# Four graph layers on one core: un-normed rows stored with their norm factors, merged scatters, indirect transfers of 128 rows

**Trace summary.** How to read it: one execution, slowest core, us unless ns; L and a number is a source line. 1 busy time by engine, 2 the same in 40 slices (tenths; PEclk the granted TensorE clock), 3 DMA queues, 4 the chain that set the end, 5 groups by cost and what they waited for, 6 DMA issues and landing times. The chain is left out here.

```text
span 4384.2 us, 89512 instructions
## 1 busy us (share of the span) xinstructions
PE 3237.8 (74%) x17524; PEld 2586.2 (59%) x17524; DVE 3041.4 (69%) x10549; ACT 2653.9 (61%) x6236; POOL 2910.4 (66%) x2826
## 2 busy tenths in 40 slices
PE   4899944444899999788888676767599757730687
PEld 2799942222688888677777555555388744520465
DVE  7788853333555555677777598898777787730898
ACT  0588832222466666799999677788777646630466
POOL 0366648888344334599999988888777557767476
PEclk9999965555899999899999888787799989975899
DMA  2588843333354444898889633333354357753344
GB/s 56 160 236 236 240 110 79 80 80 79 124 164 159 159 163 160 240 292 289 292 287 293 196 89 100 98 100 99 97 127 124 89 158 213 215 140 82 102 132 114
DMA packets 437554, 685.46 MB, mean 156 GB/s; under 512 B 171062, under 2 KB 284588, under 8 KB 437396
## 3 DMA queue, kind: packets, MB, share of 16 engines
q1 hardware_dynamic: 263572, 521.77, 38.8%
q0 software_dynamic: 173824, 162.17, 15.4%
HBM read 352.28 MB, written 339.16 MB: 158 GB/s over the span
## 5 line engine op out<-in xcount | busy, mean ns | idle before, releaser
L1099 POOL TENSOR_TENSOR mlp_r_parts<-mlp_r,mlp_r_parts 128x500 fp32r<-128x500 f32 x200 | 253.1, 1266 | 403.9 <-ACT mlp_r_parts L1085 394.8
L1239 PE MATMUL nodes_xp<-w_self,nodes_x3T 128*125 128x256 f32 x1600 | 416.7, 390 | 67.2 <-DVE nodes_elu L1340 66.3
L793 PE MATMUL gram<-gin_both,gin_am 125*128 125x257 f32 x404 | 206.4, 666 | 266.3 <-DVE gin_both L776 266.2
L1239 PEld LDWEIGHTS nodes_xp<-w_self,nodes_x3T 128*125 128x125 f32 x1600 | 269.2, 188 | 133.0 <-ACT nodes_x3T L1280 58.0
L793 PEld LDWEIGHTS gram<-gin_both,gin_am 125*128 125x128 f32 x404 | 118.5, 323 | 354.1 <-issue 335.4
L179 POOL DMA_INDIRECT by_src<-rank_recs,rank_place x100 | 119.7, 1197 | 294.6 <-DVE rank_recs L514 294.0
L1124 DVE BATCH_NORM_STATS2 mlp_stats<-mlp_y 128x500 f32 (+1 forms) x200 | 136.3, 681 | 254.9 <-ACT mlp_y L1075 254.9
L1038 PE MATMUL mlp_y<-mlp_hT,mlp_w 128*128 128x500 f32 x1200 | 296.7, 396 | 1.8 <-DVE mlp_hT L1118 1.0
L1038 PE MATMUL mlp_y<-mlp_r_parts,mlp_w 128*128 128x500 f32 x1200 | 287.3, 388 | 0.8 <-ACT mlp_y L1075 0.8
L574 PE MATMUL gram<-rank_xc 125*128 125x257 f32 (+1 forms) x1600 | 279.1, 328 | 0.0
L1383 POOL TENSOR_TENSOR nodes_v<-nodes_elu,nodes_x 125x512 f32<-125x512 f32 x200 | 254.1, 1270 | 23.8 <-ACT nodes_x L1273 22.6
(11 more groups left out here) (427 smaller groups left out, 11494.4 us busy)
## 6 DMA issues: line engine op xcount, KB each, us to landing
XX<-mlp_y SPq DMA_DIRECT2D x100, 500.0 KB
nodes_y<-XX SPq DMA_DIRECT2D x100, 500.0 KB
rank_xin<-x SPq DMA_DIRECT2D x100, 448.0 KB
XP<-rank_xc SPq DMA_DIRECT2D x100, 448.0 KB
mlp_h<-XP SPq DMA_DIRECT2D x100, 448.0 KB
nodes_x<-x SPq DMA_DIRECT2D x100, 448.0 KB
XX<-nodes_x SPq DMA_DIRECT2D x100, 448.0 KB
out<-nodes_out SPq DMA_DIRECT2D x100, 448.0 KB
```

The lines of the kernel that those rows point to most:

```text
L793: mm = pe.matmul(gram[:, m, 0:F + 1], am[:, s, 128 * m:128 * m + 128], both[:, s, 0:F + 1], start=False, stop=True, skip_group_check=True)
L1099: pool.tensor_tensor(rp[:, s, 1, m, :], r[:, s, m, :], rp[:, s, 0, m, :], ALU.subtract).then_inc(s_rp, 1)
L1239: pe.matmul(xp[:, b, j, :], x3T[:, s, k, P * j:P * j + P], w_self[:, k, 0:F], start=(k == 0), stop=False)
```

**Timings so far.**

| what | value |
|---|---|
| time, median of 3 (lowest to highest) | 4388.36 us (4388.16 to 4389.57) |
| the profiled execution: its time, its span | 4387.06 us, 4384.2 us |
| busy: TensorE, VectorE, ScalarE, GpSimd | 3237.8, 3041.4, 2653.9, 2910.4 us |
| DMA moved | 685.46 MB, 156 GB/s on average |
| packets of the queue that serves GpSimd's indirect transfers | 173824, 162.17 MB |

**Task.**

```python
x = _layernorm(x + GIN(x, src, dst, edge_weight))    # h = (1+eps) x + sum of w*x[dst] into src; two matmuls with batch norm + relu
x = _layernorm(x + GAT(x, src, dst))                 # per head: h = x @ W; e = exp(-leaky_relu(h[src].a1 + h[dst].a2)); elu(elu(sum e*h[dst] / sum e)) into src
x = _layernorm(x + ATT(x, edge_attr_8, src, dst))    # 8 heads: k[src].q[dst] + bias, softmax per dst, sum of v[src] into dst, @ Wo
x = _layernorm(x + SELF(x, src, dst))                # GAT with self loops: softmax of leaky_relu(a_src[src] + a_dst[dst]), + bias, elu
```

**Change tried.**

- `nodes` no longer makes `x1`. It stores the un-normed `u`, 256 columns, with eight more: column 256 is the factor of the first norm, 257 that of both norms, the rest zero. They go to a new tensor `B` of 3N rows of 264, in its last N rows; the first norm's passes on GpSimd are gone, and the ring of `u` is freed by its store.
- The edge stages gather these rows of 264 and apply the factor where they use a row: in `gat_edges` as a scalar operand in `lows`, `projections` and `residual` (the first two are split, since the columns of one come from the destination's row and those of the other from the source's), in `attention_scores` through the row norm it already does. The mean is taken out by subtracting the column means from the GAT weights, once, in `segments`.
- `gat_edges` writes `x2` and `xp` side by side as one row of 528, in one scatter.
- Every index tile and every tile that is gathered into or scattered from has 128 partitions instead of 125; the three added rows read row 0, or are dropped by their index. Memsets fill them once in each stage.

```diff
@@ segments
+            for meta in env["meta"]:
+                ch.go(dve.memset(meta["node"][:, :], 0.0))
+                ch.go(dve.memset(meta["other"][:, :], 0.0))
+                ch.go(dve.memset(meta["write"][:, :], DROP))
+                ch.go(dve.memset(meta["put"][:, :], DROP))
+            ch.done()
...
+            for k in range(KH):
+                ch.go(dve.scalar_tensor_tensor(out=env["w_gat"][:, k, :], in0=wsum[:, 0, 0:F + 4], scalar=-1.0 / F,
+                                               in1=env["w_gat"][:, k, :], op0=ALU.mult, op1=ALU.add))
...
@@ gin_edges
-                    dram.gather(xd[:, s, :], d["x"], meta["other"][:, at.col], s_d[s])
-                dram.gather(xs[:, s, :], d["x"], meta["node"][:, at.col], s_s[s])
+                    dram.gather(xd_all[:, s, :], d["x"], meta["other"][:, at.col], s_d[s])
+                dram.gather(xs_all[:, s, :], d["x"], meta["node"][:, at.col], s_s[s])
...
@@ nodes
-    x, u = ph.sb("x", [P, 2 * AHEAD, J, F]), ph.sb("u", [P, LONG, J, F])
-    x1 = ph.sb("x1", [P, RING, J, F])
+    x, u = ph.sb("x", [P, 2 * AHEAD, J, F]), ph.sb("u", [P, LONG, J, FA])
...
             def store(at):
-                sp.wait_ge(s_x1, at.count(2 * J, 2 * J))
-                put(x1_v, at, x1, o_1)
+                sp.wait_ge(s_r, at.count(1, 1))
+                put(u_v, at, u, o_1, AHEAD)
...
-                rsqrt(act, ch, r[:, p, :, :], lnq[:, p, :, :], q[:, p, :, :])
+                rsqrt(act, ch, u[:, both_long(at), :, F:F + 2], lnq[:, p, :, :], q[:, p, :, :])
...
-                wait(dve, s_x1, at.count(J, J - J * LONG))
+                wait(dve, o_1[at.slot(LONG) // 2], at.uses(LONG, 32))
                 wait(dve, s_x3, at.count(J, J - J * LONG))
-                dve.tensor_tensor(u[:, at.slot(LONG), :, :], zp[:, b, :, :], x[:, l, :, :], ALU.add).then_inc(s_u, 1)
+                dve.tensor_tensor(u[:, at.slot(LONG), :, 0:F], zp[:, b, :, :], x[:, l, :, :], ALU.add).then_inc(s_u, 1)
...
-            def first(at):
-                s, c = at.slot(RING), at.slot(RING) // 2
-                pool.wait_ge(s_nm, at.uses(PAIR, 2, 2))
-                wait(pool, o_1[c], at.uses(RING, 32))
-                pool.sem_inc(s_hold_p, 1)
-                for j in range(J):
-                    pool.tensor_scalar(x1[:, s, j, :], u[:, at.slot(LONG), j, :], r[:, s, 0, j:j + 1], nm[:, s, 0, j:j + 1],
-                                       ALU.mult, ALU.add).then_inc(s_x1, 1)
...
-            run_stages(pool, [(11, add), (16, outs), (6, first)], tiles, tiles, LONG, LONG)
+            run_stages(pool, [(11, add), (16, outs)], tiles, tiles, LONG, LONG)
@@ gat_edges
-                    dram.gather(xd[:, s, :], env["XX"], meta["other"][:, at.col], s_d[s])
-                dram.gather(xs[:, l, :], env["XX"], meta["node"][:, at.col], s_s[l])
-
-            def put_x2(at):
-                s = at.slot(RING)
+                    single.gather(xd_all[:, l, :], env["B"], fresh_d[:, at.col], s_d[l])
+                single.gather(xs_all[:, l, :], env["B"], fresh_s[:, at.col], s_s[l])
+
+            def put_both(at):
+                l = at.slot(LONG)
                 pool.wait_ge(s_x2, at.count(1, 1))
-                second.scatter(env["XX"], write2[:, at.col], x2[:, s, :], s_w2[s])
-
-            def put_xp(at):
-                s = at.slot(RING)
                 pool.wait_ge(s_xa, at.count(1, 1))
-                dram.scatter(env["XP"], meta["write"][:, at.col], xa[:, s, :], s_w3[s])
-            run_unrolled(pool, [(8, put_x2), (11, put_xp), (0, fetch)], T + 1)
+                double.scatter(env["pairs"], meta["write"][:, at.col], both_all[:, l, :], s_w2[l])
+            run_unrolled(pool, [(11, put_both), (0, fetch)], T + 1, LONG)
...
-                dve.tensor_scalar(low[:, s, :], hp[:, b, 0:HW], 0.0, None, ALU.min).then_inc(s_low, 1)
+                n, l = F + H1, at.slot(LONG)
+                dve.tensor_scalar(low[:, s, 0:n], hp[:, b, 0:n], xd[:, l, F:F + 1], 0.0, ALU.mult, ALU.min).then_inc(s_low, 1)
+                dve.tensor_scalar(low[:, s, n:HW], hp[:, b, n:HW], xs[:, l, F:F + 1], 0.0, ALU.mult, ALU.min).then_inc(s_low, 1)
...
-                dve.scalar_tensor_tensor(out=hg[:, s, :], in0=hp[:, b, 0:HW], scalar=0.0, in1=low[:, s, :],
-                                         op0=ALU.max, op1=ALU.add).then_inc(s_hg, 1)
+                dve.scalar_tensor_tensor(out=hg[:, s, n:HW], in0=hp[:, b, n:HW], scalar=xs[:, l, F:F + 1], in1=low[:, s, n:HW],
+                                         op0=ALU.mult, op1=ALU.max).then_inc(s_hs, 1)
+                dve.scalar_tensor_tensor(out=hg[:, s, 0:n], in0=hp[:, b, 0:n], scalar=xd[:, l, F:F + 1], in1=low[:, s, 0:n],
+                                         op0=ALU.mult, op1=ALU.max).then_inc(s_hg, 1)
...
-                dve.scalar_tensor_tensor(out=u[:, s, :], in0=elu[:, s, :], scalar=-1.0, in1=xs[:, l, :],
-                                         op0=ALU.add, op1=ALU.add).then_inc(s_u, 1)
+                dve.scalar_tensor_tensor(out=u[:, s, :], in0=xs[:, l, 0:F], scalar=xs[:, l, F:F + 1], in1=elu[:, s, :],
+                                         op0=ALU.mult, op1=ALU.add).then_inc(s_u, 1)
@@ attention_scores, attention_sums, self_scores, self_sums, rank: gathers and scatters from tiles of 128 rows, e.g.
-                dram.gather(xd[:, s, :], env["XX"], dst2[:, at.col], s_d[s])
-                dram.gather(xs[:, l, :], env["XX"], src2[:, at.col], s_s[l])
+                dram.gather(xd_all[:, s, :], env["B"], dst2[:, at.col], s_d[s])
+                dram.gather(xs_all[:, l, :], env["B"], src2[:, at.col], s_s[l])
...
@@ graph_net
-            "XP": scratch("XP", [N, FA]), "XX": scratch("XX", [2 * N, F]),
+            "B": scratch("B", [3 * N, FA]),
```

More of the change, by code:

```diff
@@ L159, in end, with rows_of @@
         self.ctx.close()
+def rows_of(tile):
+    return tile[0:P]
 def load_rows(eng, dst, src, sem):
@@ L649, in _ @@
                 ch.step(dve.tensor_copy(meta["emit"][:, :], emit[:, :]))
-                ch.step(dve.tensor_copy(meta["node"][:, 0:T], k))
-                ch.step(dve.tensor_copy(meta["node"][:, T:T + 1], k[:, 0:1]))
-                ch.step(dve.tensor_copy(meta["other"][:, 0:T], r[:, :, 1 - key]))
+                ch.step(dve.tensor_copy(meta["node"][0:P, 0:T], k))
+                ch.step(dve.tensor_copy(meta["node"][0:P, T:T + 1], k[:, 0:1]))
+                ch.step(dve.tensor_copy(meta["other"][0:P, 0:T], r[:, :, 1 - key]))
                 ch.step(dve.tensor_scalar(tmp[:, :], emit[:, :], -float(DROP), float(DROP), ALU.mult, ALU.add))
@@ L666, in _ @@
         def _(pe):
+            for k in range(KH):
+                pe.matmul(wsum[:, 0, 0:F + 4], env["ones"][:, :], env["w_gat"][:, k, :], start=(k == 0), stop=(k == 1))
+            for k in range(KH):
+                mm = pe.matmul(wsum[:, 1, 0:4], env["ones"][:, :], env["w_gat_s"][:, k, :], start=(k == 0), stop=(k == 1))
+            mm.then_inc(s_sum, 1)
             pe.wait_ge(s_n, 2)
@@ L1177, in nodes @@
     aff, w_self = env["affine"], env["w_self"]
-    x_v, x1_v, out_v = (a.rearrange("(c p j) f -> c p j f", p=P, j=4) for a in (d["x"], env["XX"][0:N, :], d["out"]))
+    x_v, u_v, out_v = (a.rearrange("(c p j) f -> c p j f", p=P, j=4) for a in (d["x"], env["B"][2 * N:3 * N, :], d["out"]))
     tiles = 2 * NCH
@@ L1200, in store @@
             def store(at):
-                sp.wait_ge(s_x1, at.count(2 * J, 2 * J))
-                put(x1_v, at, x1, o_1)
+                sp.wait_ge(s_r, at.count(1, 1))
+                put(u_v, at, u, o_1, AHEAD)
             def store_out(at):
                 sp.wait_ge(s_out, at.count(2 * J, 2 * J))
[L1206 to L1210, removed]
+                put(out_v, at, out, o_o, 2)
+            run_stages(sp, [(12, store_out), (6, store), (0, load)], NCH, NCH, unroll=AHEAD)
+            for sem in (*o_1, *o_o):
+                sp.wait_ge(sem, 32 * (NCH // AHEAD if sem in o_1 else NCH // 2))
         @block.tensor
@@ L1314, in stats @@
                     dve.bn_stats(st[:, l, :, :].rearrange("p j n -> p (j n)"),
-                                 rows[:, l, :, :].rearrange("p j f -> p f j")).then_inc(s_st, 1)
+                                 rows[:, l, :, 0:F].rearrange("p j f -> p f j")).then_inc(s_st, 1)
                 return stats
@@ L1329, in means @@
                 dve.wait_ge(s_r, at.uses(PAIR, 1, 1))
-                wait(dve, s_x1, at.count(J, J - J * RING))
                 wait(dve, s_x3, at.count(J, J - J * RING))
-                for k in range(2):
-                    dve.scalar_tensor_tensor(out=nm[:, p, k, :], in0=r[:, p, k, :], scalar=-1.0,
-                                             in1=st[:, both_long(at), :, 1], op0=ALU.mult, op1=ALU.mult).then_inc(s_nm, 1)
+                dve.scalar_tensor_tensor(out=nm[:, p, :], in0=u[:, both_long(at), :, F + 1], scalar=-1.0,
+                                         in1=st[:, both_long(at), :, 1], op0=ALU.mult, op1=ALU.mult).then_inc(s_nm, 1)
```

(68 more changed lines are left out.)

141 lines of the change are left out of this document (88 added, 53 removed).

**Effect.** Change in run time: -2.5%.

| | before | changed | ratio, 95% interval |
|---|---|---|---|
| time, median | 4388.97 us | 4278.59 us | 0.9747 (0.9730 to 0.9764) |
| span of the profiled execution | 4384.2 us | 4270.6 us | |
| GpSimd busy | 2910.4 us | 2283.4 us | |
| VectorE busy | 3041.4 us | 3076.2 us | |
| packets of the indirect transfers' queue | 173824 | 67568 | |

The account below looks back on a forecast made before the run. Only stages whose slowest resource the change touches can move: GpSimd in the node stage, transfer issue in GAT (then VectorE) and the paced stages. 4388 - 40 - 15 - 25 + 4 = 4312 us, range 4215 to 4390.

Parts of the forecast that it names:

- The 128 rows: Stages paced by indirect-transfer issue: some 600 issues, each 0.04 us cheaper with 128 rows than with 125, saving 25 us.
- The attention scores: Counted with the sparse sums and the last stage's fetch as paced by some 600 transfer issues, sharing the 25 us gain.
- `nodes`: Node stage: GpSimd limits and loses two 556 ns passes a tile; at most 66 us can go, 40 us counted.
- GAT: GAT stage: one of four transfers goes, VectorE then limits; a 6.3 us tile becomes 6.1 to 6.2, gaining 15 us.
- Preparation: Ahead of the edge stages: longer preparation gives back 4 us.
- The strongest way to slower: Paced stages: 128 rows cost 0.2 us more to issue, 120 us over 600, ending near 4450 us; slower overall 0.12.

**Why the total came out near the forecast while its terms did not.**

The measured gain of 110 us has one main cause: GpSimd issues an indirect transfer of 128 rows in 0.95 to 1.09 us in most groups, where one of 125 rows took 1.20 to 1.31, and three stages are paced by those issues. (One gather in GAT stayed at 1.22 us.) With the 128 rows alone, put into the kernel before, the time was 4255 us; with everything of the change except the 128 rows it was 4419 us; the kernel before took 4391 us beside them. The forecast was 4312 us, and the time of 4279 lies inside its range of 4215 to 4390, but by errors that cancel, which is luck.

- **The 128 rows, counted at 25 us: the step that was most mis-sized.** It put 0.04 us on each of 600 issues, from the spread of the 125-row transfers among themselves, where the rows could show nothing on 128. The saving was 0.13 to 0.30 us an issue, by group: 63 us in the sparse sums, 27 in the last layer's fetch, and 28 in the attention sums, a stage that the forecast had not counted at all. The row count matters by how it divides. The counts whose largest divisor up to 16 is 14, 15 or 16 (126, 120, 112 and 128 rows) took 945 to 1097 ns in the median, with no order among them; 125 rows, with 5, took 1187; 127 rows, with 1, took 2543. The Trainium skill's page "DMA: Bandwidth & Descriptors" ("Why a DMA increments its semaphore by 16 and not by 1", paragraph "How many engines") states that a DMA is spread over the largest number of engines up to 16 that divides the outer dimension of both its sides. The issue times here agree in so far as the two counts with small divisors are the dear ones, 1187 ns at 125 rows and 2543 ns at 127; over how many engines a transfer went no run here shows. The packets of the transfers' queue fell from 173824 to 67568 for about the same bytes.
- **The attention scores were named among the stages paced by issue; that failed.** Their gather's issue fell from 1211 to 949 ns, and the stage took 365.6 us with the 128 rows alone, as before (365.5). The gathers themselves took only 5 us less, 300 us from the first start to the last instead of 305, and the filling of spare rows behind them took that back. GpSimd was issuing nearly all the time there before, but TensorE was busy 234 of 260 us as well, and 235 with the 128 rows alone; that TensorE's chain was the other limit is a reading that no run tested. Of the whole change this stage came out 8 us longer.
- **`nodes`, counted at 40 us: the direction held, the size was 14 us.** GpSimd was the busiest engine (58 of 60 us) and two passes of 0.56 us a tile did go. The step that failed was to take ScalarE's idle tenth for room. ScalarE was busy 54.4 of 60 us before and 55 after, and the stage was only 14 us shorter. Of the 30 us in 360 that ScalarE was still idle, 19 were waits for its own step just before, between the short steps of the row norms. Giving one of ScalarE's passes of 0.6 us a tile to the freed GpSimd brought the stage from 717.5 to 675.7 us, 42 us, while the DMA engines rose from 297 to 318 GB/s: they were not the limit.
- **GAT, counted at 15 us: it failed, with 8 us lost.** The move of the limit from GpSimd to VectorE was foreseen, and so, nearly, was the work that VectorE gained: 0.36 us a tile was counted, and 0.40 measured (319.09 us in 57 tiles before, 336.12 in 56 after). The step that failed took VectorE's busy time, counted at 6.1 to 6.2 us, for the time of a tile. Its work came to 6.0 us, but once in each turn of the loop of eight tiles it stood idle for up to 3.3 us, 22 us in 360 or 0.4 us a tile; before, such waits had been 20 us, hidden behind GpSimd. With it a tile takes 6.4 us, where it took 6.3 when GpSimd set the pace. The work was also made up otherwise than counted: the two small passes take 0.21 and 0.20 us, and the three wide ones grew from 427, 414 and 417 ns to 480, 476 and 476, with the scalar read from a tile instead of a constant; part of each is hidden behind the next pass. With the factor left out and these passes put back to their old form, GAT fell from 658 to 627 us.
- **Preparation, counted at 4 us, held** for the part ahead of the sparse sums, which grew by 4.6 us. Later stages that fill their spare rows on VectorE pay again: ahead of the attention sums two such fills of 1.76 and 1.82 us, with the gaps around them, cost 5 us that were not counted. In the table by stages they stand in the row of the attention scores.
- **The strongest way to slower, a dearer issue at 128 rows, did not come.** A dearer issue does exist one row below: 2543 ns at 127 rows.

The part of the change beside the 128 rows is thus a loss of 23 us here: 4279 us with it, 4255 without. By stages of the profiled executions 14 us were gained in `nodes`, and 18 lost in GAT and 8 in the attention scores. Why the attention scores lose is open: their gathers take 307 us with the whole change and 300 with the 128 rows alone, and a VectorE pass of theirs, `att_q`, grew from 167 to 273 ns a tile, but no run took that apart.

**What to carry to other kernels.**

Before work is moved off the engine that issues indirect transfers, look at the row count of a transfer: padding 125 rows to 128 was worth some 135 us alone here (4391 to 4255 us), where the rewrite of two stages gave 6, while 127 rows would have been dearer than either. An engine at nine tenths whose idle time lies between its own dependent steps can be full, as ScalarE was here, and the way to find out is to take one pass from it. And work moved to an engine at nine tenths has to be priced with the operand form that it will really have, and added to that engine's work and its standing waits, not to its work alone.

**What was not expected of the hardware.**

The issue time of an indirect transfer does not grow with its rows: 112 rows 997 ns, 120 rows 1036, 125 rows 1187, 126 rows 988, 127 rows 2543, 128 rows 945 (medians, in stages with little else on GpSimd for the last four; the transfer that took 997 ns with 112 rows took 1097 with 128). With 127 rows the fetch moved 35 GB/s, with 128 it moved 108, as the two stretches inside it show, the first with 127 rows, the second with 128:

```profile
3900.00:4140.00 240.00, 0.00 (x0) 0.00 (x0) 0.00 (x0) 0.00 (x0) 156.27 (x62) 0.50 0.19 35
```

```profile
3830.00:3930.00 100.00, 0.00 (x0) 0.00 (x0) 0.00 (x0) 0.00 (x0) 75.70 (x80) 0.50 0.39 108
```

The columns are those of the stretches above. With 127 rows GpSimd issues 62 transfers in 240 us, with 128 it issues 80 in 100 us; all other engines are idle in both.

A VectorE pass can also stretch while GpSimd issues a transfer. The same pass over 125x256 elements, `gat_g`, took 290 ns on average where no issue overlapped it, 378 ns with GAT's factor left out and an issue under way, and 519 ns with 125 rows in the changed kernel, where every one was overlapped. That is a coincidence in time in the traces; no run varied it by itself.
